# Weights of a four-layer LoRA chain: pieces in the order of use, 4 KB rows, two queues in turn

**Profiler page.** The page is one execution under the profiler, slowest core; times in us unless marked ns, Lnnn a source line. Parts: engine busy times, 40 slices in busy tenths (PEclk is TensorE's granted clock), DMA queues, the critical chain, the costliest instruction groups (busy, mean ns, idle before and its releaser), DMA issues.

```text
span 65.2 us, 836 instructions; the slowest of 8 cores (63.3 to 65.2 us)
## 1 busy us (share of the span) xinstructions
PE 51.0 (78%) x301; PEld 42.5 (65%) x301; DVE 34.9 (54%) x62; ACT 33.5 (51%) x60; POOL 9.7 (15%) x14
## 2 busy tenths in 40 slices
PE   2950009990039999999999999999999899999940
PEld 2930004750037758543888999999999779999930
DVE  4100254700034400596999999999768749852120
ACT  0000871500070600969997949893988996552220
POOL 4000288100000500000188830000000000000000
PEclk9999999999955559999999999999999999999999
DMA  0678999999999999868576999998200000000003
GB/s 0 158 207 179 276 319 316 276 334 285 279 285 396 406 334 305 257 234 321 116 216 186 318 303 290 295 345 320 118 10 0 10 0 0 0 0 0 0 31 130
DMA packets 5316, 12.81 MB, mean 196 GB/s; under 512 B 800, under 2 KB 1200, under 8 KB 5312
## 3 DMA queue, kind: packets, MB, share of 16 engines
q1 hardware_dynamic: 3568, 8.08, 38.9%
q10 hardware_dynamic: 1296, 3.34, 16.2%
q0 software_dynamic: 448, 1.34, 7.2%
HBM read 12.50 MB, written 0.26 MB: 196 GB/s over the span
## 4 chain that ended last, share of the span: by engine, by line
PE 66%; DMA 23%; SPq 3%; ACT 2%; issue 1%
DMA w_raw<-gu 23%; PE banks L619 19%; PE banks L628 10%; PE banks L842 9%; PE banks L663 8%; PE banks L638 7%; PE banks L715 2%; PE banks L701 2%; PE banks L689 2%; PE banks L708 2%; PE banks L777 1%; PE banks L678 1%; SPq L308 1%; ACT w_hl L354 1%; PE banks L679 1%; PE banks L826 1%
## 5 line engine op out<-in xcount | busy, mean ns | idle before, releaser
L472 DVE TENSOR_TENSOR w_hl<-w_raw,w_hl 128x512 fp32r<-128x512 f32 (+2 forms) x23 | 20.7, 931 | 10.1 <-ACT w_hl L354 10.0
L354 ACT ACTIVATE w_hl<-w_raw 128x512 fp32r<-128x512 f32 (+2 forms) x23 | 18.0, 819 | 9.9 <-DMA w_raw<-gu 9.9
L619 PE MATMUL banks<-w_hl,x_hl 128*128 128x512 f32 (+1 forms) x36 | 12.2, 464 | 4.5 <-ACT w_hl L354 4.5
L619 PEld LDWEIGHTS banks<-w_hl,x_hl 128*128 128x128 f32 x36 | 8.0, 235 | 8.0 <-ACT w_hl L354 5.7
L638 PE MATMUL banks<-w_raw,x_raw 128*128 128x512 f32 x12 | 7.3, 726 | 5.6 <-DMA w_raw<-gu 5.6
L842 PE MATMUL banks<-w_hl,x_hl 128*128 128x256 f32 x48 | 7.6, 292 | 0.0
L638 PEld LDWEIGHTS banks<-w_raw,x_raw 128*128 128x128 f32 x12 | 2.6, 233 | 7.2 <-issue 6.9
L628 PE MATMUL banks<-w_hl,x_hl 128*128 128x512 f32 (+1 forms) x18 | 6.7, 455 | 0.0
L842 PEld LDWEIGHTS banks<-w_hl,x_hl 128*128 128x128 f32 x48 | 6.4, 190 | 0.0
L715 PE MATMUL banks<-warm 128*128 128x256 f32 x26 | 5.4, 355 | 1.2 <-DVE warm L522 1.2
L619 PE MATMUL banks<-w_hl,act_hl 128*128 128x256 f32 x40 | 5.7, 285 | 0.0
(11 more groups left out here) (83 smaller groups left out, 65.1 us busy)
## 6 DMA issues: line engine op xcount, KB each, us to landing
w_raw<-down_pairs SPq DMA_DIRECT2D x4, 512.0 KB, 6.1
w_raw<-gu ACTq DMA_DIRECT2D x4, 256.0 KB, 7.3
w_raw<-gu SPq DMA_DIRECT2D x4, 256.0 KB, 12.0
w_raw<-gu ACTq DMA_DIRECT2D x2, 512.0 KB, 13.5
w_raw<-gu SPq DMA_DIRECT2D x2, 512.0 KB, 20.4
w_raw<-l_w SPq DMA_DIRECT2D x4, 256.0 KB, 9.1
w_raw<-l_w SPq DMA_DIRECT2D x2, 512.0 KB, 9.7
w_raw<-gu ACTq DMA_DIRECT2D x2, 352.0 KB, 18.3
```

The lines of the kernel that those rows point to most:

```text
L354: return nc.scalar.activation(dst, src, ACT.Copy)
L472: return nc.vector.tensor_tensor(dst, src, hi.bitcast(F32), ALU.subtract)
L619: mm(dst, x[rows, part, tile(k)], weights(0, i, cols), stop=True, start=(first and i == 0 and part == 0), skip_group_check=True)
```

**Starting point.**

| what | value |
|---|---|
| time, median of 3 runs | 68.48 us (67.44 to 69.71) |
| span of the profiled execution | 65.2 us, slowest of 8 cores (63.3 to 65.2) |
| the profiled execution's own time | not recorded beside its span |
| TensorE busy | 51.0 us (78%), 301 matmuls |
| VectorE, ScalarE busy | 34.9 us, 33.5 us |
| moved by DMA | 12.81 MB, mean 196 GB/s |
| DMA queues of SyncE, ScalarE, GpSimd | 8.08, 3.34, 1.34 MB |

**Task.**

```python
# x: (8, 128, 512); F = 1376; ranks 16, 16, 32, 16
# layer 0: a gated FFN with LoRA on each of its three matrices
gate = x @ W_gate.T + 0.5 * (x @ A_gate[i].T) @ B_gate[i].T
up   = x @ W_up.T   + 0.5 * (x @ A_up[i].T)   @ B_up[i].T
act  = silu(gate) * up
x = x + act @ W_down.T + 0.5 * (act @ A_down[i].T) @ B_down[i].T
# layer 1: LoRA alone
x = x + (x @ B1[j].T) @ A1[j].T
# layer 2: a square matrix with LoRA of rank 32
x = x + x @ W2.T + 0.5 * (x @ A2[k]) @ B2.T
# layer 3: a square matrix, a bias, LoRA of rank 16
x = x + x @ W3.T + bias + (x @ A3[l].T) @ B3[l].T
```

**Change tried.** The kernel is written anew around 20 pieces. Piece 0 holds the first gate tile and the first tile of `x` (640 columns), piece 1 the rest of `x` and the first up tile (896 columns); each later piece holds gate and up of one tile side by side, or two row tiles (1024 columns, 4 KB a row; pieces 9 and 10 have 1408 columns). ScalarE's queue has the indices and pieces 1, 3, 5, 7 and 9, SyncE's all the others. All of chunk 0 is multiplied in float32 without a split, and nothing of chunk 1. The low-rank factors lie in blocks of 32 rows or columns in place of 3 or 4 interleaved copies; the LoRA of the down matrix rides on the tail's rows, the bias on the rows of layer 3's LoRA. Identity is made on GpSimd, `consts` is gone. 20 fillers stand ahead of the first product, none later.

```diff
-GU_PIECES = [(0, w, [k]) for w in range(2) for k in range(KT)] + \
-    [(c, w, [k, k + 1]) for c in range(1, CHUNKS) for w in range(2) for k in range(0, KT, 2)]
-EXACT = (0, 7, 8, 9, FIRST_L2 - 1)
-ON_ACT = [n for n in range(1, FIRST_L2, 2) if n not in OVER]
+C0 = [0, 1, 2, 3, 4]
+C1 = [5, 6, 7, 8]
+C2 = [9, 10]
+DOWN = [11, 12, 13, 14, 15]
+W2 = [16, 17]
+W3 = [18, 19]
+PIECE_COLS = [640, 896] + [1024] * 3 + [1024] * 4 + [4 * CHUNK_W[2]] * 2 + [1024] * 9
+ON_ACT = [1, 3, 5, 7, 9]
+OVER = {11: 2, 12: 3, 13: 4, 14: 5, 15: 6, 16: 7, 17: 8, 18: 9, 19: 10}
...
-            sp.dma_start(x_raw[:, :], x_t).then_inc(x_landed, 16)
-            sp.dma_start(index_parts_sb[:, :], index_parts).then_inc(index_landed, 16)
-            for n in range(PIECES):
-                if n == KT:
-                    sp.dma_start(consts_sb[:, :], consts).then_inc(consts_landed, 16)
+            for n in range(15):
+                if n not in ON_ACT:
+                    piece(n)
+            sp.dma_start(w_raw[0:TAIL, TAIL_AT:TAIL_AT + HID], down_tail).then_inc(tail_landed, 16)
+            piece(15)
+            piece(16)
+            sp.dma_start(l2_b_raw[:, :], l2_b).then_inc(l2_b_landed, 16)
+            for n in (17, 18, 19):
+                piece(n)
...
+            nc.scalar.dma_start(index_parts_sb[:, :], index_parts).then_inc(index_landed, 16)
             for n in ON_ACT:
                 nc.scalar.dma_start(raw_piece(n), piece_source(n)).then_inc(w_landed[n], 16)
...
-            pieces_hi(0, 1, 2, 3, 4, 5, 6)
-            lora_cols_hi("gu", "gu_a")
-            pieces_hi(7)
+            unit_hi(5, None)
+            act.wait_ge(low_done, LOW_N["gu"])
...
-            keep_warm(6)
-            pe.wait_ge(x_landed, 16)
-            gu_high(0)
...
+            keep_warm(20)
+            gu_exact(0)
+            gu_exact(1)
+            pe.wait_ge(identity_ready, 1)
+            for k in range(KT):
+                nc.tensor.matmul(banks[:, RESID[k // 2], tile(k % 2)], x_raw(k), identity[:, :], is_transpose=True,
+                                 start=(k % 2 == 0), stop=True, skip_group_check=True)
+            for n in C0[2:]:
+                gu_exact(n)
+            pe.wait_ge(cols_copied, COPIED_N["gu"])
+            for k in range(KT):
+                last = mm(low("gu", slice(0, ROWS)), three_blocks(gu_a_cols, k), x_raw(k), start=(k == 0))
+            last.then_inc(low_done, 1)
+            pe.wait_ge(x_lo, X_N["x"])
+            gu_split(5, 0)
+            gu_split(5, 1)
+            gu_split(6, 0)
+            gu_split(6, 1)
+            gate_up_lora(0)
```

More of the change, by code:

```diff
@@ L81 @@
-GATHERS = ("gu_a", "gu_b", "down_a", "down_b", "l3_l1_b", "l1_a", "l3_a", "l2_a")
+C0 = [0, 1, 2, 3, 4]
[4 more added lines that the diff above has]
+W3 = [18, 19]
+PIECES = 20
+PIECE_COLS = [640, 896] + [1024] * 3 + [1024] * 4 + [4 * CHUNK_W[2]] * 2 + [1024] * 9
+RAW_GU = [sum(PIECE_COLS[:n]) for n in range(11)]
+TAIL_AT = sum(PIECE_COLS[:11])
+RAW_COLS = TAIL_AT + HID
+X_AT = 512
+GATE0_AT, UP0_AT = 0, 1024
+ON_ACT = [1, 3, 5, 7, 9]
+OVER = {11: 2, 12: 3, 13: 4, 14: 5, 15: 6, 16: 7, 17: 8, 18: 9, 19: 10}
@@ new lines @@
+RAW_AT = [RAW_GU[n] if n not in OVER else RAW_GU[OVER[n]] for n in range(PIECES)]
+SPLIT = C1 + C2 + DOWN + W2 + W3
+SPLIT_AT = {n: sum(PIECE_COLS[m] for m in SPLIT[:i]) for i, n in enumerate(SPLIT) if n not in W2 + W3}
+SPLIT_COLS = SPLIT_AT[15] + 1024
+SPLIT_AT |= {n: SPLIT_AT[C1[i]] for i, n in enumerate(W2 + W3)}
+UNITS = [(n, None) for n in C1 + C2 + DOWN[:4]] + [(n, i) for n in (15, 16, 17) for i in range(2)] + \
+    [(n, None) for n in W3]
+UNIT_N = {u: i + 1 for i, u in enumerate(UNITS)}
@@ L84, in lora_chain_program, with units_of @@
+def units_of(n):
+    return [u for u in UNITS if u[0] == n]
+GATHERS = ("l0_a", "gu_b", "down_b", "l1_a", "l1_b", "l2_a", "l3_a", "l3_b")
+BLOCK = 32
+GU_B_ROWS, ROWS, L3_ROWS = 2 * BLOCK, 3 * BLOCK, 3 * BLOCK + 2
+ROWS_OF = {"l0_a": P, "gu_b": GU_B_ROWS, "down_b": BLOCK, "l1_a": P, "l1_b": ROWS, "l2_a": P, "l3_a": P,
+           "l3_b": L3_ROWS}
+G = len(GATHERS)
+GU_A = 2 * KT * RANK
 def lora_chain_program(nc):
@@ L109, in piece_source @@
     def piece_source(n):
[L110 to L117, removed]
+        for pieces, source in ((C0[2:], gu0), (C1, gu1), (C2, gu2), (DOWN, down_pairs), (W2, l2_w), (W3, l3_w)):
+            if n in pieces:
+                return source[n - pieces[0]]
+        return (piece0, piece1)[n]
     ctx = ExitStack()
@@ L157, in lora_chain_program @@
[L157 to L164, removed]
+        gu_a_cols = sb("gu_a_cols", [P, KT, 3, BLOCK])
@@ new lines, in lora_chain_program @@
+        l2_b_rows = sb("l2_b_rows", [P, HID], F32R)
+        l3_b_raw = sb("l3_b_raw", [L3_ROWS, HID])
+        l3_b_rows = sb("l3_b_rows", [L3_ROWS, HID], F32R)
+        t_gu = [sb(f"t_{n}", [ROWS, SEQ], F32R) for n in ("gate", "up")]
+        t_l1 = sb("t_l1", [ROWS, SEQ], F32R)
+        t_l2 = sb("t_l2", [P, SEQ], F32R)
+        t_l3 = sb("t_l3", [P, SEQ], F32R)
+        identity = sb("identity", [P, P])
+        index_parts_sb = sb("index_parts_sb", [P, 3 * G + 2], I32)
+        index_scaled = sb("index_scaled", [P, G], I32)
@@ L165, in lora_chain_program @@
+        index = sb("index", [P, G], I32)
         warm = sb("warm", [P, HALF], F32R)
         scratch = sb("scratch", [P, 1])
[L168 to L174, removed]
+        gu_scale = [index_parts_sb[0:ROWS, 3 * G + w:3 * G + w + 1].bitcast(F32) for w in range(2)]
@@ L179, in lora_chain_program, with tile @@
         X1_T, X3_T, WARM = (0, 1), (2, 3), 4
-        LOW_AT = {"gate": 0, "down": SEQ, "l1": 2 * SEQ, "l2": 3 * SEQ, "l3": 0}
+        LOW_AT = {"gu": 0, "down": SEQ, "l1": 2 * SEQ, "l2": 3 * SEQ, "l3": 0}
+        COLS_OF = [slice(0, HALF), slice(HALF, HID)]
+        def tile(k, n=1):
+            return slice(k * SEQ, (k + n) * SEQ)
         def gate_bank(c):
@@ L240, in lora_chain_program, with gu_b_chunk @@
+        COLS_N = {"down": 1, "l2": 2, "l3": 3}
+        B_N = {"gu0": 1, "gu1": 2, "gu2": 3, "l1": 4, "l2": 5, "l3": 6}
         LOW_N = {"gu": 1, "down": 2, "l1": 3, "l2": 4, "l3": 5}
-        X_STEP = {"x": (1, 1), "x1": (2, 3), "x2": (4, 5)}
+        T_HI_N = {"gate": 1, "up": 2, "l1": 3, "l2": 5, "l3": 7}
+        T_N = {"gate": 1, "up": 2, "l1": 3, "l2": 4, "l3": 5}
+        X_N = {"x": 1, "x1": (2, 3), "x2": (4, 5)}
         RESID_N = {"down": 1, "l2": 3, "l3": 5}
+        def gu_b_chunk(tensor, rows, c):
+            return tensor[rows, CHUNK_0[c]:CHUNK_0[c] + CHUNK_W[c]]
@@ L282, in lora_chain_program @@
-        T_DONE = {}
-        for t_name in LOW_N:
-            T_DONE[t_name] = sum(len(v) for v in list(T_HALVES.values())[:len(T_DONE) + 1])
-        def t_part(which):
-            name, half = which
-            if half == "gu":
-                rows = slice(0, GU_ROWS)
-            else:
-                rows = slice(0, P) if half is None else slice(half * ROWS, (half + 1) * ROWS)
-            return t_rows[name][rows, :], rows
-        def low_name(name):
-            return "gate" if name == "gu" else name
@@ L425, in _ @@
-            pieces_hi(9)
-            silu(0)
-            pieces_hi(10, 11, 12)
-            act_hi_part(0)
-            pieces_hi(13, 14, 15)
-            lora_cols_hi("down", "down_a")
+            act.wait_ge(w_landed[0], 16)
+            act.wait_ge(w_landed[1], 16)
+            copy(x_hl[:, 0, :], x_raw(0, KT)).then_inc(x_hi, 1)
+            unit_hi(5, None)
+            act.wait_ge(low_done, LOW_N["gu"])
+            act.wait_ge(index_landed, 16)
+            for w in range(2):
+                nc.scalar.activation(t_gu[w][:, :], low("gu", slice(0, ROWS)), ACT.Copy,
+                                     scale=gu_scale[w]).then_inc(t_hi, 1)
@@ new lines, in _ @@
+            unit_hi(13, None)
+            act.wait_ge(low_done, LOW_N["down"])
+            nc.scalar.activation(act_tail[TAIL:P, :], low("down", slice(0, BLOCK)), ACT.Copy,
+                                 scale=L0_SCALE).then_inc(down_t_ready, 1)
+            unit_hi(14, None)
+            b_hi_rows(gathered["l1_b"], l1_b_rows[:, :], l1_b_raw[:, :])
+            a_hi("l2_a", l2_a_cols, l2_a_raw[:, :], RANK2)
+            a_hi("l3_a", l3_a_cols, l3_a_raw[:, :], RANK)
+            unit_hi(15, 0)
@@ new lines, in _ @@
+            copy(t_l2[ROWS:P, :], t_l2[0:BLOCK, :]).then_inc(t_hi, 1)
+            unit_hi(18, None)
+            x_copy("l2", 0)
+            act.wait_ge(x2_transposed, 1)
+            x_hi_half(X3_T[0], 0)
+            b_hi_rows(gathered["l3_b"], l3_b_rows[:, :], l3_b_raw[:, :])
+            unit_hi(19, None)
+            act.wait_ge(x2_transposed, 2)
+            x_hi_half(X3_T[1], 2)
+            act.wait_ge(low_done, LOW_N["l3"])
+            copy(t_l3[0:BLOCK, :], low("l3", slice(0, BLOCK))).then_inc(t_hi, 1)
@@ L557, in _ @@
-            pieces_lo(13, 14, 15)
+            dve.wait_ge(x_hi, X_N["x"])
+            lo(x_hl[:, 1, :], x_raw(0, KT), x_hl[:, 0, :]).then_inc(x_lo, 1)
```

(186 more changed lines are left out.)

788 lines of the change are left out of this document (294 added, 494 removed).

**Predicted.** Bound by the order in which weights land up to the end of gate and up, then by TensorE; waits -4.5 +2, clock -3.0, products +0.4, fillers and sums -1.2, start -1.5: about -8, to 60.5 us, range 57.5 to 63.5.

**After the run.** The edit cost 2.4% of the run time.

The changed kernel takes 69.15 us (median of 4 runs, 68.42 to 69.46) against 67.96 us of the kernel before in the same comparison (67.03 to 69.71). The ratio is 1.0238 with a 95% interval of 1.015 to 1.0327: slower, where 60.5 us and faster were forecast; whether it is slower by more than 2% the interval leaves open. The profiled execution took 69.18 us; its span is 67.0 us against 65.2.

What follows compares the result with a forecast made beforehand.

Steps and rivals of the forecast that it cites:

- the serial stages behind the down matrix: Behind the down stage, to 63.1 us in the kernel before: they keep their 13.6 us.
- the dropped fillers: Fourteen fillers of 0.12 us, with small sums merged into others: about 1.2 us given back, the rest becoming idle time.
- The down stage: It ended at 49.5 us and would end near 41; transfers up to the last down piece land at 37 us.
- start of the first product: At the kernel's start: TensorE begins at 8 us in place of 9.76, -1.5 us.
- TensorE idle after it: In the early weight stream: the long wait goes (-4.5 us), waits of about 2 us in all remain (+2).
- cost of the low clock: From 18.4 to 30 us, clock 0.74 on average: its cost of about 3.0 us goes.
- TensorE's work: Chunks 0 and 1: eight exact products in chunk 0, none in chunk 1, +0.4 us net; about 1.2 us back elsewhere.
- a wait of 4.5 us: TensorE's 4.48 us wait, until 18.40 us, for its next two pieces: split into waits of about 2 us in all.
- The list of landings: Early weight pieces: 0 and 1 estimated at 8 us, 2 and 3 near 10.5 us, 4 near 14 us.
- equal rows in the order of use: Weight stream: both queues get such pieces, in place of 4 KB rows on ScalarE's queue and 2 KB on SyncE's.
- The rival that the prediction named: Early stream: pieces 2 to 4 land late, low clock after, 68.5 us; chances within 2% 0.05, slower by over 2% 0.02.

**Why the prediction was wrong.**

The main cause: behind the down matrix, in layers 1 to 3, the changed kernel takes 18.0 us where the kernel before took 13.2 (from the medians of the cores), and this loss of 4.8 us is more than the 3.1 us that the new stream of weights had gained until then. With only two things altered there (VectorE's copy of a layer-2 residual half ahead of the last weight split, and the 14 matmuls on zeros put back in layer 1), those stages took 14.6 us and the kernel 65.46 us against 67.61, ratio 0.972.

1. The prediction let the serial stages behind the down matrix keep their 13.6 us. This is the step that turned the sign. The prediction looked at the weights' arrival, and these stages run after the last transfer. But the rewrite also gave ScalarE and VectorE a new order of work there. VectorE copied a finished residual half (0.42 us) only after a split of 1.22 us for later use, and TensorE stood 2.17 us for it. With that one line moved, the stretch from the first layer-2 copy to the last copy fell from 8.92 to 6.73 us; on cores at the full clock it is 8.4 against 6.7 us, so the order alone costs 1.7 us.

2. The prediction counted the dropped fillers, with small sums merged into others, as about 1.2 us given back. The fillers had sat in waits, so removing them gave nothing: layers 1 and 2 took 7.88 us on the three cores that kept the full clock there without fillers, and 7.87 to 7.89 us on all eight with the fillers put back. And it cost clock. Without them TensorE was busy 2.99 us of 5 from 45 us on, and on core 2 the next 5 us had a granted clock of 0.50, that is 1.2 GHz. Five cores had 0.50 to 0.66 there and took 9.02 to 9.89 us for layers 1 and 2; the other three, as idle before, had their low clock only in layer 3. All eight cores had a mean clock of 0.79 to 0.91 from 46 to 62 us. Fillers put back alone held 1.00 through layer 2 and saved 1.2 us there by the median, but on seven cores the gap in layer 3 then drew the low clock behind itself and 0.7 us was lost again. Together with the moved copy the clock stayed at 0.98 or more. The Trainium skill, "TensorE: Matmul & The Clock Gate", Part 1, says that the throttled state is the default and that activity releases it. These runs agree: 0.50 without and 1.00 with the fillers on the same core in the same stage.

3. The sizes of the two, core by core: the late stages took 17.6 us (median), 16.3 us on the one core that, with the fillers back and the copy still late, had the full clock throughout (7.88 + 8.40 us), and 14.6 us with the copy moved as well. So about 1.3 us of the loss was clock and 1.7 us order. What remains, 14.6 against 13.2 us, is, by the traces alone, a lost stagger. The kernel before finished the first half of the residual 1.95 us before the second (copies at 46.66 and 48.61 us), the changed one 0.47 us before (45.03 and 45.50 us), so layer 1's first half no longer starts under the down matrix. Counted from the first half's copy, the late stages take 61.80 - 46.66 = 15.1 us before, and 59.87 - 44.79 = 15.1 us with the two edits. No run put the stagger back, so this part is worked out and not shown by an experiment.

4. The down stage was to end near 41 us in place of 49.5, which was most of the forecast 8 us. It ended at 45.5 against 48.6 us (medians), 3.1 us earlier. Up to that end the medians of the cores give this; the clock's cost is TensorE's busy time in short stretches times what the granted clock lacked of 1.00, an estimate, and so is the work that is left (short waits inside it included).

   | up to the end of the down matrix, us | before | changed | difference | forecast |
   |---|---|---|---|---|
   | start of the first product | 9.1 | 5.1 | -3.9 | -1.5 |
   | TensorE idle after it | 4.9 | 5.4 | +0.4 | -2.5 |
   | cost of the low clock | 2.2 | 1.7 | -0.5 | -3.0 |
   | TensorE's work | 32.5 | 33.4 | +0.9 | +0.4, less part of 1.2 |

   - The waits: a wait of 4.5 us was to shrink to 2 us. It was cut up and not shortened: 2.94 + 1.41 + 2.20 = 6.6 us on the slowest core, 5.4 us by the median. The earlier start made up for much of it, since piece 0 was there by 5.1 us and not at 8. Piece 1 was used at 9.16 us (8 had been estimated) and piece 3 at 13.86 us (10.5 had been estimated). The list of landings stopped at piece 4, and piece 5, the first one to be split, landed so late that its split began at 18.2 us (median), while TensorE had finished the exact chunk.
   - The low clock: 3.0 us were to come back. From 14 to 30 us the mean was 0.79 on the slowest core before and 0.89 on that of the changed kernel. But on four other cores of the changed kernel the low clock came earlier, behind the wait for piece 1 (core 0: 0.66 from 9 to 14 us). It moved with the waits and hardly went away: 0.5 us came back.
   - The stages after the first silu: that silu came 3.5 us earlier and the down end 3.1 us, so nothing was gained between them. The splits of the late down pieces were queued behind work for layers 1 to 3 and behind a wait for TensorE; with them moved ahead, the time from the third silu to the down end fell from 10.25 to 9.41 us. The prediction had priced TensorE's work there, not what feeds it.

5. Both queues were to get equal rows in the order of use. The start was right: the 4.48 us wait that it named is gone in its old place. But two queues side by side are still not one order: piece 1 was used at 9.16 us though piece 0 had been used at 5.20. With all pieces on one queue piece 1 was used at 7.13 us on the same core, and the first silu started 1.4 us earlier than in kernels measured beside it that kept two queues. The Trainium skill, "DMA: Bandwidth & Descriptors", section "Queues, rings and completion order", says that each transfer engine takes turns between the queues that have work for it; the later landing of piece 1 beside a busy second queue agrees with that.

6. The rival that the prediction named (queues that share unevenly, or gathers that take the engines, so that pieces 2 to 4 land as late as before: 68.5 us) came out with nearly its time, but for another reason. Pieces 1 to 3 were used by 14 us, the wait that ended at 18.40 us was gone, and the first silu came 3.5 us earlier; the time was lost behind the down matrix, where that rival had nothing.

With all four edits (copy moved, fillers back, down splits first, one queue) the kernel took 63.60 us, ratio 0.9405. So about half of the forecast gain of 8 us was within reach with these pieces of weights; it had gone into the order of ScalarE's and VectorE's work, into the clock and into the second queue.

**What to carry to other kernels.**

When a rewrite moves a stream, compare every engine's list of work in the stages that the stream doesn't touch: a 0.4 us copy behind a 1.2 us split cost 1.7 us, and 2.2 us with the low clock that followed. Split or convert ahead of need in idle time, but let results that the next stage waits for go first. Before fillers are dropped from short waits, look at how much of each stretch TensorE works there, and on every core; and follow the landing estimates to the first piece that needs a further step, not to the last that is used as it comes.

**What the runs showed of the hardware that was not expected.**

- The low clock moves with the gaps. With the gap of layer 1 filled, it appeared in layer 3 (0.80 and 0.76 on core 2 from 55 to 63 us); with both removed it was gone from all late stretches of the slowest core, and no core had under 0.98 from 46 to 62 us.
- The same idle time doesn't cost the same on every core. In the changed kernel cores 2 and 3 were busy 2.99 and 2.98 us of the 5 from 45 us on; the next 5 us had 0.50 on core 2 and 1.00 on core 3, which had 0.64 from 60 to 63 us. Its late stages took 17.5 us, those of core 2 18.7 us.
- In the kernel with all four edits the slowest core had the full clock in all 40 slices although TensorE still waited 1.57 us, 1.09 us and 1.68 us early on; the kernel before, with one wait of 4.48 us, had 0.74 from 18.4 to 30 us. It was not so on every core of that kernel: core 2 had 0.89 from 14 to 30 us.
- One queue moved as much as two: from 18.4 to 30 us the median of the cores was 339 GB/s with all pieces on SyncE's queue, and 339 GB/s in the changed kernel, both at a DMA share of about 1.00.
